# A norm's root ahead of a copy, an S2 sum and two token tiles moved ahead of the product P6

**Profiler page.** The page is one execution under the profiler, slowest core; times in us unless marked ns, Lnnn a source line. Parts: engine busy times, 40 slices in busy tenths (PEclk is TensorE's granted clock), DMA queues, the critical chain, the costliest instruction groups (busy, mean ns, idle before and its releaser), DMA issues.

```text
span 2273.9 us, 25800 instructions
## 1 busy us (share of the span) xinstructions
PE 2233.3 (98%) x10088; PEld 1845.4 (81%) x10088; DVE 1819.9 (80%) x1815; ACT 1162.6 (51%) x1263; POOL 163.1 (7%) x138
## 2 busy tenths in 40 slices
PE   7889999999999999999999999999999999999999
PEld 6678888888888888888888888888888888888887
DVE  8789799887778996887778788876877788767766
ACT  5465454464555554544535555347744553477442
POOL 3200000000000000000000000000010000000100
PEclk9999999999999999999999999999999999999999
DMA  4466647455475754352642664446277634462752
GB/s 172 145 156 146 173 118 151 139 147 150 119 213 157 218 105 105 96 108 58 142 116 56 167 185 111 75 111 148 41 163 211 187 102 74 111 147 39 165 141 84
DMA packets 150839, 298.61 MB, mean 131 GB/s; under 512 B 6528, under 2 KB 31104, under 8 KB 150720
## 3 DMA queue, kind: packets, MB, share of 16 engines
q0 software_dynamic: 52272, 106.96, 27.1%
q1 hardware_dynamic: 98304, 189.94, 24.0%
q10 hardware_dynamic: 144, 0.06, 0.0%
HBM read 217.12 MB, written 29.49 MB: 108 GB/s over the span
## 4 chain that ended last, share of the span: by engine, by line
PE 84%; DVE 10%; issue 3%; ACT 2%; POOL 0%; DVEq 0%; POOLq 0%; ACTq 0%
PE ps L957 82%; DVE ring_lo L1564 2%; PE tp L760 1%; DVE pb_lo L1564 1%; PE ps L810 1%; ACT pb_hi L1168 1%; ACT ring_hi L1146 1%; DVE pb_raw L1653 1%; DVE pb_raw L1654 1%; DVE reg_w L1592 1%; DVE pb_raw L1647 1%; DVE pb_raw L1652 1%; DVE pb_raw L1648 0%; DVE vs L1605 0%; DVE reg_h L1710 0%
## 5 line engine op out<-in xcount | busy, mean ns | idle before, releaser
L957 PE MATMUL ps<-pb_hi,ring_hi 128*128 128x512 f32 x3136 | 971.2, 391 | 13.7 <-DVE pb_lo L1564 12.5
L957 PE MATMUL ps<-pb_lo,ring_hi 128*128 128x512 f32 x3136 | 967.3, 390 | 0.0
L957 PE MATMUL ps<-pb_hi,ring_lo 128*128 128x512 f32 x3136 | 966.9, 390 | 0.0
L957 PEld LDWEIGHTS ps<-pb_hi,ring_hi 128*128 128x128 f32 x3136 | 586.1, 188 | 139.3 <-issue 19.9
L957 PEld LDWEIGHTS ps<-pb_lo,ring_hi 128*128 128x128 f32 x3136 | 589.7, 188 | 123.3
L957 PEld LDWEIGHTS ps<-pb_hi,ring_lo 128*128 128x128 f32 x3136 | 589.4, 188 | 123.1
L1146 ACT ACTIVATE ring_hi<-reg_w 128x1024 fp32r<-128x1024 f32 x190 | 201.4, 1060 | 376.0 <-PE ps L957 315.3
L1564 DVE TENSOR_TENSOR ring_lo<-reg_w,ring_hi 128x1024 fp32r<-128x1024 f32 x192 | 234.5, 1221 | 77.6 <-ACT ring_hi L1146 77.5
L1146 ACT ACTIVATE ring_hi<-reg_h 128x1024 fp32r<-128x1024 f32 x108 | 114.8, 1063 | 283.2 <-PE ps L957 217.0
L1710 DVE TENSOR_TENSOR reg_c<-reg_c,ps 128x1024 f32<-128x1024 f32 x124 | 150.9, 1217 | 113.2 <-PE ps L957 113.1
L1168 ACT ACTIVATE pb_hi<-pb_raw 128x1024 fp32r<-128x1024 f32 x116 | 123.0, 1060 | 137.2 <-DVE pb_raw L1654 56.3
(11 more groups left out here) (197 smaller groups left out, 1610.7 us busy)
## 6 DMA issues: line engine op xcount, KB each, us to landing
reg_w<-in_L_conv_W SPq DMA_DIRECT2D x64, 1024.0 KB, 5.5
reg_w<-in_L_conv_W POOLq DMA_DIRECT2D x32, 1024.0 KB, 8.6
reg_h<-reg_h POOLq DMA_DIRECT2D x16, 1024.0 KB, 8.7
reg_f<-reg_f POOLq DMA_DIRECT2D x13, 1024.0 KB, 9.6
reg_f<-x_scratch SPq DMA_DIRECT2D x24, 512.0 KB, 6.6
reg_w<-reg_w POOLq DMA_DIRECT2D x10, 1024.0 KB, 8.0
reg_c<-reg_c POOLq DMA_DIRECT2D x9, 1024.0 KB, 8.2
x_scratch<-reg_c SPq DMA_DIRECT2D x16, 512.0 KB, 6.3
```

What stands on the lines that cost most here:

```text
L957: last = nc.tensor.matmul(ps[h][:, e * HALF:(e + 1) * HALF], w[:, e * P:(e + 1) * P], m, start=p in (P1, P5, P2) and k == 0 and i == 0, st ...
```

**Timings so far.**

| what | value |
|---|---|
| median of 3 runs | 2274.3 us |
| the profiled execution's own time | 2275.68 us |
| its span | 2273.9 us |
| TensorE (PE) busy | 2233.3 us, 98% |
| VectorE (DVE) busy | 1819.9 us, 80% |
| ScalarE (ACT) busy | 1162.6 us, 51% |
| mean granted TensorE clock | 0.997 |
| PE busy in 72 to 86 us | 7.51 of 14.00 us |
| PE busy in 114 to 136 us | 14.73 of 22.00 us |

**Task.**

```python
xn = _ln(x, g_ssm, b_ssm)
A_cont = -jnp.exp(log_A)
dt = jax.nn.softplus(jnp.einsum('bsrc,c->bsr', xn, w_dt) + b_dt)
cs = jnp.cumsum(dt * A_cont, axis=1)
log_M = cs[:, :, None, :] - cs[:, None, :, :]
M = jnp.where(tmask[None, :, :, None], jnp.exp(log_M), 0.0)
ssm_out = jnp.einsum('btjr,bjrc->btrc', M, xn) + x        # a scan over the tokens
fn = _ln(ssm_out, g_ffn, b_ffn).reshape(b, s, d * d)
h = jax.nn.gelu(fn @ W1 + bb1, approximate=False)
y = (h @ W2 + bb2).reshape(b, s, d, d)
x = ssm_out + y
# second layer: group norm, q/k/v products, softmax, output product
```

**Modification.** On ScalarE the root of the second norm is issued ahead of the copy of batch 1's token tile 7 instead of behind it and two gain halves. On TensorE the third and fourth row sums of batch 1 are issued between the decay tiles and token tile 0 instead of ahead of them; VectorE's `dt_sum(2)` goes behind two scans. The transposes of token tiles 4 and 5 go from the end of step 3 to the place ahead of its last quarter. VectorE's `sums(1)`, the first half of S2 for unit 0, goes from step 2 of the loop to `second_half(1)`, behind `z_tile(4)`. Row sums 4 to 7 of batch 1 stay behind step 3.

```diff
--- before.py
+++ after.py
@@ -871,11 +871,12 @@
             token_tile(1, 6)
             row_sums(1, 0)
             token_tile(1, 7)
-            for i in range(1, 4):
-                row_sums(1, i)
+            row_sums(1, 1)
             decay_tile(1, 0)
             decay_tile(1, 1)
+            row_sums(1, 2)
             token_tile(2, 0)
+            row_sums(1, 3)
             decay_tile(1, 2)
             states(1, 0)
             token_tile(2, 1)
@@ -900,9 +901,12 @@
                 if (gs, k) == (1, 3):
                     states(1, 6)
                     states(1, 7)
+                if (gs, k) == (3, 2):
+                    token_tile(2, 4)
+                    token_tile(2, 5)
                 if (gs, k) == (3, 3):
-                    for i in range(4, T):
-                        token_tile(2, i)
+                    token_tile(2, 6)
+                    token_tile(2, 7)
                     for i in range(4, T):
                         row_sums(1, i)
 
@@ -1096,12 +1100,10 @@
             for t in range(4):
                 z_copy(1, t + 3)
                 gain_half(t)
+            root(NORM2, 3, lo)
             z_copy(1, 7)
-            gain_half(4)
-            gain_half(5)
-            root(NORM2, 3, lo)
-            gain_half(6)
-            gain_half(7)
+            for t in range(4, T):
+                gain_half(t)
             dt_abs_value(2)
             z_copy(2, 0)
             z_copy(2, 1)
@@ -1522,9 +1524,9 @@
             dve.wait_ge(scan_done, T)
             nc.vector.tensor_copy(last[:], xn[0][:, :, HALF - 1]).then_inc(last_rdy, 1)
             norm_end(NORM2, 3, lo)
-            dt_sum(2)
             scan(1, 0)
             scan(1, 1)
+            dt_sum(2)
             scan(1, 2)
             output(1, 0)
             scan(1, 3)
@@ -1550,6 +1552,7 @@
                     dve.wait_ge(rs_rdy, 5)
                     dve.wait_ge(xn1_st[1], 16 * 4)
                     z_tile(4)
+                    sums(1)
                     evict(2)
                     z_tile(6)
                     evict(3)
@@ -1825,8 +1828,6 @@
                 made = more and p in differences(n) and not loads_t(n)
                 if made:
                     b_add(n, p, h)
-                if gs == 2:
-                    sums(1)
                 if gs + 2 < STEPS * NU:
                     a_low(gs + 2)
                 if more and p == P6 and in_place(n):
```

**Estimate beforehand.** The change was to act between 63 and 136 us, before the matmul steps settle into TensorE's own pace. Terms 0.5 + 0.5 + 2.4 = 3.4 us, less 0.1 for a tie, gave 2271.0 us, range 2268.3 to 2273.8.

**Effect.** Run time stayed within half a per cent, down by 0.16%.

The kernel took 2271.82 us, the median of 18 runs (2270.09 to 2272.69), against 2275.16 us for the kernel before in 18 runs on the same chips (2272.9 to 2277.39). The ratio is 0.9984 with a 95% interval from 0.9978 to 0.9990; between the medians lie 3.34 us.

What follows compares the result with a forecast made beforehand.

Steps and rivals of the forecast that it cites:

- 2.4 us from S2, less 0.1 because the unmoved row sums end just ahead of P6: Before P6: S2's sum and ScalarE's rounding leave the chain, 2.4 us; P6 starts near 126.4 instead of 129.85.
- 0.5 us from two token tiles moved into step 3: Late tiles: two fill the place ahead of the step's last quarter; last transposes and the work behind end about 0.5 us earlier.
- About 0.5 us from the earlier root and the split row sums: Second norm: Newton steps start some 2.5 us earlier; third scan near 75.1 in place of 75.7, so about 0.5 us remains.
- A shift gained early lasts to the end: Behind 63 to 136 us TensorE is 9 tenths busy in every slice, so an early shift should last.
- No gain, near 2276.5 us, if the gaps near 70 us leave TensorE at half clock: Front: three row sums at twice 1.82 us push bias sum and scans back about 5.5 us; no separate chance given.

Runs made afterwards that it cites:

- the front alone: Against the kernel before: only root ahead of the copy, two row sums behind the decay tiles, bias sum behind two scans; 2274.82 us, ratio 0.9996.

**Why the prediction held in its sum, and where a step missed.**

The main cause of the measured outcome is the S2 move. One quarter sum of VectorE (1.23 us) and ScalarE's rounding that waits for it stood between the right operand's sum and P6's first matmul. Done some 14 us earlier, where VectorE had waited 2.92 us for TensorE, they left the chain. With S2 moved alone the kernel took 2273.16 us against 2275.37 before, 2.21 us less; with S2 alone put back into the whole change it took 2274.21, and each of those 11 runs was longer than each of the 18 of the whole change. From VectorE's copy of the last late tile (token tiles 4 to 7 are the late ones) to P6 it was 11.2 us in all profiles with S2 in its old place and 8.8 us in all with S2 moved.

Point by point:

- **2.4 us from S2, less 0.1 because the unmoved row sums end just ahead of P6: right.** The traces give 11.18 - 8.84 = 2.34 us. P6 stands 0.30 us behind the row sums after the change, waiting for its own low part.
- **0.5 us from two token tiles moved into step 3: right, a little small.** The stretch from step 2 to VectorE's copy of the last late tile shrank from 15.14 to 14.47 us, 0.67 us, with the tiles alone as with everything. Of it 0.33 us are the idle time ahead of the last two tiles, and 0.21 us their own transposes, which took 1.91 in place of 2.12 us.
- **About 0.5 us from the earlier root and the split row sums: this step failed in its size.** From batch 1's last token tile to P2 the gain measured 0.05 us in the whole change, and 0.04 us with the front alone, whose time of 2274.82 us against 2275.37 is within the spread. That the last row sum holds the third scan was foreseen; the low part then started 0.34 us earlier. Not foreseen was that VectorE's two gain halves (the multiply and add that end the norm) run beside GpSimd's four of the same kind: shifted against them, the pair took 1.29 in place of 0.99 us, its second half 837 in place of 530 ns. Holding GpSimd back gave the pair its 0.99 us again, but then VectorE's two low parts took 2.77 in place of 2.46 us, the first of them 1.64 in place of 1.33, and P2 began no earlier. The Trainium skill, page "SBUF — State Buffer", section "Who interferes with whom", says that VectorE and GpSimd share a pair of ports which one instruction holds to its end while the other waits, that `tensor_scalar` on VectorE can take this pair, in its modes that use two ports, and that a VectorE instruction with two SBUF inputs contends with one of GpSimd that reads SBUF. The times here agree with it for a `tensor_scalar` (837 in place of 530 ns) and for a subtraction (1.64 in place of 1.33 us).
- **A shift gained early lasts to the end: right.** It was 3.91 us at 156.56 us, and 3.9 us in the spans.
- **No gain, near 2276.5 us, if the gaps near 70 us leave TensorE at half clock: it did not come.** The three row sums took 1.96 us each in the trace, like the one ahead of them. The danger is real without the change, though: with only the two token tiles moved, so with the old order at the front, the profiled execution of 2276.4 us showed the transposes at 76.11 us taking 1.91 in place of 1.04 us, and P2 began 21.95 us behind the last token tile in place of 20.36. The times point the same way. Of the kernels with the old order (before the change, S2 alone, the two tiles alone) 17 of 73 runs lay 1.49 us or more above the median of their group, and the others at most 0.51; of those with the new order (the whole change, the front alone, the change with S2 put back) none of 40 lay more than 0.87 above. So the new front may spare the kernel such an execution, a gain that the terms named here do not hold. That is not shown: only one of the 17 was profiled.

The three terms by rows are 2.34 + 0.67 + 0.05 = 3.06 us, against a forecast of 3.3 and 3.34 us between the medians. That the sum came so near is in part luck: 0.45 us too much for the front stood against 0.17 us too little for the tiles and 0.28 us that no row explains. Those 0.28 us lie within the interval of the ratio, which spans 2.3 to 5.0 us; whether the new front's missing long runs are part of them is open. The profiled execution shows 1.15 us more in P2, for its twelve first matmuls ran 4.51 in place of 5.46 us and the decay tile behind them was quicker as well. That is TensorE's clock in that execution: with one and the same front the twelve took 4.45 us in one profile and 5.36 in another. It should not be booked to the change.

**What to carry to other kernels.**

Look for the small operation that another engine's step waits for, in the last waits ahead of a large product, and do it wherever its own engine stands idle earlier; the chain is shorter by the operation and by the step that waits for it. Measure such a change by distances between fixed points in several traces: here the distance from step 2 to VectorE's copy of the last late tile, and the one from there to P6, agreed within 0.02 us among all profiles with the same order there, where the times of one kernel spread over 1.3 to 4.5 us. Where TensorE's clock differs between executions a distance moves too: the one from P2's first matmul to step 2 went from 16.63 to 17.83 us. Before counting a gain that passes through VectorE, see what GpSimd does in those microseconds.

**What the runs showed of the hardware.**

- The clock of TensorE came back at different times behind the same gap. In the profiles of the kernels before and after, S2 alone, the front alone, the two tiles alone and the change with S2 put back, in this order, it stood idle for 5.36 to 5.39 us ahead of P2, and the first twelve matmuls behind it took 5.46, 4.51, 5.46, 4.45, 5.27 and 5.36 us; over 85 to 92 us the granted clock was 0.53 (close to the lower level, 1.2 of 2.4 GHz) before the change, 0.76 after it, and 0.59 with S2 put back.
- GpSimd's four gains of 128x512 took 8.53 us when it started 0.60 us ahead of VectorE's pair, and 6.83 us at 0.33 us ahead, with 0.30 us more for VectorE's pair: between the two engines a shift of 0.27 us went with a change of who waited. So it was in all six profiles in which nothing held GpSimd back, two with 0.60 and four with 0.33 us; one of the four, with only the two token tiles moved, has the old order at the front, so it is the shift and not the order that goes with it.
